# A pair of attention groups weighted together, behind the next pair's scores

## The edit

In the main loop of TensorE the weighted values of a group were made one step after its transposes, so in every step. Now both groups of a duo are weighted in the even step that follows, one after the other, behind the scores of the next duo. Odd steps hold only the transposes and the key unit.

```diff
@@ -1645,7 +1645,8 @@
                     count_bad()
                 if g % 2 == 0 and g // 2 + 1 < DUOS:
                     scores(g // 2 + 1)
-                if g >= 1:
+                if g >= 2 and g % 2 == 0:
+                    weighted(g - 2)
                     weighted(g - 1)
                 if g >= 2 and g % 2 == 0:
                     turn_inverse(g // 2 - 1)
```

## What the kernel has to compute

```python
Q = proj(query, wq, bq, sq)
K = proj(key, wk, bk, sk)
V = proj(value, wv, bv, sk)
scores = jnp.einsum('bhqd,bhkd->bhqk', Q, K) / np.sqrt(D_K)
scores = jnp.where(mask[:, None, :, :] == 0, NEG, scores)
attn = jax.nn.softmax(scores, axis=-1)
ctx = jnp.einsum('bhqk,bhkd->bhqd', attn, V)
...
x = x + _L0_xattn_ref(_layernorm(x, axis=-1), ctx_1024, ctx_1024, mask_BxSxS2_ik0, ...)
x = x + _L0_attn_ref(...)
x = x + _L0_ffn_ref(...)
```

## Baseline

| | before |
|---|---|
| time, median of 3 (lowest) | 246.6 us (245.98) |
| profiled execution: its own time | 245.1 us |
| its span on the slowest core | 243.3 us |
| TensorE busy | 216.3 us (89%) |
| VectorE busy | 184.0 us (76%) |
| ScalarE busy | 157.7 us (65%) |
| GpSimd busy | 104.5 us (43%) |

### Its profile

The page is one execution under the profiler, slowest core; times in us unless marked ns, Lnnn a source line. Parts: engine busy times, 40 slices in busy tenths (PEclk is TensorE's granted clock), DMA queues, the critical chain, the costliest instruction groups (busy, mean ns, idle before and its releaser), DMA issues.

```text
span 243.3 us, 5811 instructions; the slowest of 8 cores (240.3 to 243.3 us)
## 1 busy us (share of the span) xinstructions
PE 216.3 (89%) x2131; PEld 172.8 (71%) x2131; DVE 184.0 (76%) x612; ACT 157.7 (65%) x429; POOL 104.5 (43%) x130
## 2 busy tenths in 40 slices
PE   0682999999999999999999999369899999999994
PEld 0432778888887888788888786368656888885972
DVE  2386848897899889999889796378695498942793
ACT  2316539988888988888988982237968441365231
POOL 0030406988898555975404441500792152060040
PEclk9996799999999999999999999959999999999999
DMA  6999362106070353112100000400000000000000
GB/s 149 218 286 303 91 205 36 69 0 175 3 217 4 88 164 101 40 49 67 66 3 4 1 3 3 139 4 0 0 0 3 0 0 3 0 0 4 0 3 22
DMA packets 7875, 15.33 MB, mean 63 GB/s; under 512 B 1440, under 2 KB 4768, under 8 KB 7840
## 3 DMA queue, kind: packets, MB, share of 16 engines
q1 hardware_dynamic: 7840, 14.89, 21.6%
HBM read 14.75 MB, written 0.13 MB: 61 GB/s over the span
## 4 chain that ended last, share of the span: by engine, by line
PE 58%; DVE 18%; ACT 8%; POOL 5%; issue 5%; DMA 4%; SPq 1%; POOLq 0%; DVEq 0%
PE psT L1572 9%; PE psOK L1511 8%; PE psOK L1519 7%; PE psOK L1586 6%; PE psS L1556 5%; DMA arena<-wk 4%; DVE arena L1309 4%; PE psS L1769 4%; PE psT L1769 2%; PE psOK L1607 2%; DVE stat L951 2%; PE psOK L1594 2%; POOL arena L582 2%; PE psOK L1769 2%; PE psT L1488 2%
## 5 line engine op out<-in xcount | busy, mean ns | idle before, releaser
L753 ACT ACTIVATE arena<-arena 128x256 f32<-128x256 f32 x112 | 55.5, 502 | 0.7 <-DVE arena L1059 0.7
L1059 DVE CUSTOM_DVE_ANT_0 arena<-psS,arena 128x256 f32<-128x256 f32 x128 | 46.6, 420 | 4.5 <-issue 4.5
L547 POOL TENSOR_TENSOR cl<-arena,ch 128x1024 fp32r<-128x1024 f32 x8 | 19.5, 2435 | 37.7 <-DVE ch L1005 37.7
L761 ACT COPY arena<-psT 128x512 f32<-128x512 f32 x64 | 33.8, 580 | 2.2 <-PE psT L1572 2.1
L1572 PE MATMUL psT<-cst,arena 128*128 128x128 f32 x256 | 33.3, 273 | 0.5 <-ACT arena L761 0.5
L1572 PEld LDWEIGHTS psT<-cst,arena 128*128 128x128 f32 x256 | 29.2, 140 | 3.1 <-ACT arena L761 0.8
L601 POOL TENSOR_TENSOR arena<-arena,cst 128x256 f32<-128x256 f32 x16 | 9.9, 618 | 33.9 <-DVE arena L1065 33.7
L1488 PE MATMUL psT<-cst,arena 128*128 128x128 f32 x32 | 7.1, 387 | 18.3 <-DVE arena L963 18.3
L753 ACT ACTIVATION_READ_ACCUMULATOR arena<-arena 128x1 f32 x112 | 21.7, 194 | 0.0
L1586 PE MATMUL psOK<-arena 128*32 128x128 f32 x512 | 20.6, 279 | 0.0
L1519 PE MATMUL psOK<-wvh,ch 128*128 128x256 f32 x64 | 19.7, 308 | 0.0
(11 more groups left out here) (248 smaller groups left out, 570.7 us busy)
## 6 DMA issues: line engine op xcount, KB each, us to landing
arena<-ctx_tail SPq DMA_DIRECT2D x8, 512.0 KB, 4.0
win_then_head<-mask_head SPq DMA_DIRECT2D x8, 384.0 KB, 3.7
arena<-mask_tail SPq DMA_DIRECT2D x8, 256.0 KB, 7.2
X<-x SPq DMA_DIRECT2D x4, 256.0 KB, 6.8
win_then_head<-winT SPq DMA_DIRECT2D x1, 1024.0 KB, 13.1
arena<-wqkv SPq DMA_DIRECT2D x1, 768.0 KB, 4.4
late_weights<-woutT SPq DMA_DIRECT2D x1, 512.0 KB, 14.9
arena<-wq SPq DMA_DIRECT2D x1, 256.0 KB, 7.0
```

What stands on the lines that cost most here:

```text
L547: pool.tensor_tensor(cl[h][:, :, :], ctx_t[h], ch[h][:, :, :].bitcast(F32), ALU.subtract).then_inc(cl_ready, 1)
L753: act.activation(SM[g % 2][:, k, :], SM[g % 2][:, k, :], ACT.Exp, bias=least(g, k), scale=-1.0, accum_out=sums[:, g % 4, k:k + 1]).then_in ...
L761: act.copy(PT[g % 2][:, 2 * h:2 * h + 2].rearrange("p k t q -> p (k t q)"), psT[h][:, :]).then_inc(pt_ready, 1)
L1059: dve.tensor_tensor_reduce(SM[g % 2][:, k, :], ps_s[k][:, TAIL * (g % 2):TAIL * (g % 2) + TAIL], msk_b[s % 2][:, TAIL * j:TAIL * j + TAIL] ...
```

## Measured

New time over old: 0.9931, so faster.

The changed kernel takes 244.63 us (median of 5, 244.11 to 245.04) against 246.6 us: the ratio is 0.9931, with a 95% interval of 0.9907 to 0.9955. That is 1.7 us (1.1 to 2.3 us) less: clear of the noise, though under 2%. The ratio leaves out one slow execution of the kernel before (271.2 us), which is why it gives 1.7 us where the two medians are 2.0 us apart.

The account below looks back on a forecast made before the run. The prediction took TensorE's instruction stream to bound the main loop; +1.3 us of key-unit waits less 1.2 us of saved weight-load idleness gave about +0.1 us, no change: 246.8 us, 8 times in 10 between 244.6 and 249.8 us.

Parts of the forecast that it names:

- That TensorE bounds the loop and loses no work: Main loop: TensorE's instruction stream is the limit, without visible gaps between duos; the odd step's 16 small matmuls (0.58 us) only move.
- The gain: Weight-load idleness before about 31 weighted blocks, 0.16 us each: a pair's second block loses perhaps half, 15 x 0.08 = 1.2 us.
- The cost: Thirteen key units in the loop each wait 0 to 0.2 us, say 0.1, after VectorE's later value-unit copy: 1.3 us.
- VectorE's normalising began without a slip: VectorE's chain after the inverse transposes, beginning at 118.38, was to slip only 0.1 us, the inverse being done by about 118.5.
- That the last steps hold the same work: Last steps, where no units are left: the order between last transposes and last weighted block holds the same work; no size given.
- The strongest way to the other side: VectorE copies so late that key units wait 0.4 us and more adds on: 5.2 us, 252 us; slower by over 2%: 0.11.

## Afterwards

### Why the prediction was wrong

The forecast was no change, +0.1 us, from a gain of 1.2 and a cost of 1.3 us. Measured are 1.7 us less for the whole time and 1.27 us less for the main loop (116.1 to 114.8 us, from its first transposes to the last row of projection matmuls). The time of 244.63 us lies just inside the lower end of the stated range, 244.6 to 249.8 us.

**That TensorE bounds the loop and loses no work: right.** Its instruction counts are equal, and the period of a duo fell from 7.20 us to about 7.1 us.

**The gain, "perhaps half" of 0.16 us per pair, 1.2 us in all: this step failed.** The forecast took the idle time in front of the weight loads of weighted blocks, 0.16 us each, and counted on half of it for the second block of a pair. The main cause of the faster time is that each pair saves 0.14 us, nearly in full: 32 weighted matmuls side by side take 1.01 us, two blocks of 16 apart took 1.15 us. Over 16 pairs that is 2.2 us. The idle time itself fell from 5.0 to 2.4 us. I halved a number that the idle row gave whole, for overlap that no row showed, and counted 15 pairs where there are 16.

Three runs bound the cause. With the inverse transposes between the two blocks, both still in the even step, each block took 0.57 us again and the loop rose from 114.8 to 119.85 us. With one block ahead of the transposes and the other behind the scores, the blocks took 0.58 us and the loop 120.0 us, part of it in waits for VectorE. With the kernel before, but the semaphore waits moved away from the front of each block, the intervals stayed 0.97 and 0.57 us, so the waits are not what a lone block pays. What it pays is the change to and from another kind of matmul: the blocks use the array as four strips of 32 columns (128*32 in the rows), the scores as four strips of 32 rows, everything else whole. Two inverse transposes took 0.19 us in front of whole-array matmuls, and 0.37 us in front of a block.

The Trainium skill says in "TensorEngine Tiling (Array Packing)", section Key Properties, that a change of tiling mode, though not of tile, drains TensorE. By that rule a duo before had five such changes (into and out of the odd block, transposes to scores, scores to block, block to inverse) and has three now. The trace agrees: from transposes to scores and from scores to block the intervals kept their 0.97 and 0.91 us, and two changes fewer go with 0.14 us less. That it is a drain inside the array, rather than another price of the same change, no run here shows.

**The cost, thirteen key units waiting 0.1 us each for VectorE's copy of the value unit, 1.3 us: right in mechanism, too large.** All 13 key units of the changed loop start 0.05 or 0.15 us after the end of that copy, and in 11 of 13 steps the copy starts 0.04 us after the value unit's last matmul. The 13 intervals from transposes to key unit sum to 13.17 us, 0.7 us more than 13 times the 0.96 us that led to a block before. VectorE's normalising began without a slip, as the forecast nearly had it, and the copy waited for TensorE's value unit. The kernel before already had 0.2 us of such waits in two steps, and 0.15 us before one inverse transpose, and these vanished. The six key units with 0.15 us instead of 0.05 are those that also wait for a part of the context in the code; whether that second wait is the reason, no run shows.

**Not forecast: the first duo.** TensorE there had no block to run while ScalarE copied the transposes out, and steps that took 1.49 and 0.97 us took 1.95 and 1.07 us: 0.56 us lost. The block missing from the first odd step was the cause: with the first block alone put back there, those intervals were 1.50 and 0.97 us, but the next key unit waited longer for VectorE, 1.42 us from the transposes instead of 1.10, the first pair was unpaired again, and the loop stayed at 114.8 us.

**That the last steps hold the same work: right, but they wait more.** Where no unit is left, two transposes in a row wait 0.15 us more for ScalarE's copy, and one projection comes 1.11 us after the transposes where the block came after 0.97: 0.3 us.

**The sum.** From the loop's 116.1 us: 2.2 off for the pairs, 0.35 off for old waits gone, 0.7 on for the odd steps, 0.2 off again because transposes behind a late key unit follow it 1.46 instead of 1.49 us later, 0.56 on for the first duo, 0.3 on for the last steps. From the last inverse transposes to the end it is 1.80 us in both kernels. That leaves 1.2 us off, against 1.27 measured.

**The strongest way to the other side, 252 us through key units that wait 0.4 us: did not come**, but the run with one block ahead of the transposes shows that it was close by. There the key unit waited 0.1 to 0.2 us in most steps, with 1.18 us on average from transposes to key unit, and the loop was 5.1 us longer than with both blocks behind the scores.

### What to carry to other kernels

Where TensorE is the limit, count the changes between whole-array, row-strip and column-strip matmuls per turn of the loop, and put blocks of one kind side by side: here two changes were worth 0.14 us of a 7.2 us period, and 0.32 us where a run put a block between two whole-array neighbours. Take the idle time in front of a group of weight loads at its full value until a row shows that it overlaps. Then trace the closed chain through the other engines. In the changed loop each key unit already starts right behind VectorE's copy of the value unit, and VectorE's own chain has 0.15 us of slack in a duo of 7.07 us, so further savings on TensorE alone would soon turn into waits there.

### What the runs showed of the hardware that was not expected

Two inverse transposes (L1594) took 0.19 us in front of whole-array matmuls and 0.37 us in front of a block of column strips. So the change into a block cost 0.18 us there, and 0.07 us per change isn't a constant.

At a granted clock of 0.81 the change is worth more. The changed loop took 128.4 us and that of the kernel before with its waits moved 132.5 us. This is 4.1 us apart, against 1.8 us between the same two kernels at the full clock. The kernel before itself was not traced at that clock, but its spans agree: cores with a mean clock of 0.813 to 0.815 took 268.6 to 270.8 us in it, and 264.7 to 265.9 us in the changed one, on the same chip. The pairs give 2.4 us of the 4.1, with 1.19 us for 32 matmuls against twice 0.67. The rest is the odd step. Scores and blocks started 1.15 us after the transposes, the key unit 0.95 or 1.05 us after them, as early as at the full clock. TensorE and VectorE on core 0 of the changed kernel at 0.81:

```profile
120.06 1.22 PE L1572 MATMUL psT<-cst,arena 128*128 128x128 f32 x8
121.10 0.52 PE L1511 MATMUL psOK<-ch,wkh 128*128 128x512 f32 x1
```

```profile
120.27 0.69 DVE L1047 COPY arena<-psOK 128x512 f32<-128x512 f32 x1 [0.33 <-PE psOK L1519]
```

At both clocks the key unit starts 0.05 or 0.15 us after the end of VectorE's copy, and the copy takes 0.69 us. This points to the copy, and not TensorE, as what sets the 0.94 us of the full clock. With the ratio of the intervals to the scores (0.97 against 1.15 us), the 0.95 us would be 0.8 us there, an estimate from these rows; no run with an earlier copy shows it. Why a key unit gets in sooner behind the transposes than scores or a block at 0.81, the price of the change of kind or something else, stays open.
